# A transformer layer in one kernel: loads reordered, LayerNorm's small arithmetic moved to GpSimd, routing in nine VectorE operations a batch

## The chip, the cores and the metric

The kernel runs on one NeuronCore of a Trainium2 chip. The metric is the device time of one execution in microseconds (us), as a median over runs; a profile of one execution is read beside it. The engines are named as in the profile: PE (TensorE), DVE (VectorE), ACT (ScalarE), POOL (GpSimd), and SP, which only issues DMAs.

## The reference

Four batches of 256 tokens, 256 features each. First a cross step: `x` is normalised (LayerNorm without weights), it and the context are rounded to FP8 values with one scale per tensor (448 over the largest magnitude), multiplied, scaled back, and the mask is added as a bias. Then a mixture of experts: 16 experts of inner width 176, two per token, plus a shared expert of inner width 352.

```python
x = x + (fp8_round(layernorm(x)) @ fp8_round(ctx) + mask)      # per batch, 256 x 256 x 256
t = layernorm(x).reshape(-1, 256)                              # 1024 tokens
scores = softmax(t @ gate_w.T)                                 # 16 experts
weights, indices = top_k(scores, 2)
y = sum_e swiglu(t, w1[e], w3[e], w2[e]) * weight_of(e)        # only the two chosen experts count
z = swiglu(t, sw1, sw3, sw2)                                   # shared expert, all tokens
out = x + y + z
```

## The kernel before, in words

The 1024 tokens are 8 tiles of 128 rows, two to a batch. Everything is written out by hand: each engine has one in-order program, and semaphores are the only links between them. So the order in which a step stands in an engine's program is part of the schedule.

**Start.** SP loads `x` (four DMAs, 256 KB each), the context (two, 512 KB each), the gate, the shared expert's weights `sw` and the 16 experts' weights. In the midst of the weights it also writes blank rows over the whole table `x_slots` in DRAM (one DMA of 4144 KB from a zeroed stretch `blank`). DVE takes moments of `x` (`moments`), adds epsilon, POOL takes the power -0.5 (`root`), DVE multiplies mean by it (`shifts`), ACT normalises (`normalise`), PE transposes (`turn_y`). DVE finds the largest magnitudes of context and of normalised `x`; PE spreads them; `scales` makes the factors.

**Per batch.** ACT scales (`scale_ctx`, `scale_x`), DVE rounds in three operations each (`round_ctx`, `round_x`), PE multiplies (`attention`), DVE adds the product to `x1` (`attend`, which also waits for the mask that a DMA issued by POOL has added to `x1`), and takes moments again. POOL's `root` and ACT's `normalise` (numbers B to B+3) give `t`; PE transposes it (`turn_t`), ACT keeps it (`keep_xT`), PE makes the gate's logits (`gate_logits`).

**Routing.** `choose` finds the two largest logits of each token and makes two rows of zeros and ones over the 16 experts (`picked`, and their sum `chosen`). PE counts the tokens ahead of each (`prefix`, matmuls with a triangle and with ones). `slots` turns the count into a row number of `x_slots`; each expert has one tile of 128 rows, and a token past the 128th gets a number outside the table. POOL then scatters the rows of `t` to `x_slots` with indirect DMAs, four a batch (`place_batch`). `spill_slots` computes where the tokens beyond 128 go (15 overflow tiles), `tile_experts` which expert each overflow tile belongs to; POOL scatters those with 14 more indirect DMAs (`spill`).

**Shared expert.** In between, PE runs `shared_up(0)` to `shared_up(8)` and `shared_down(0)` to `shared_down(2)`; ACT takes the silu, DVE the product (`shared_mul`), and `add_z` adds the result to `x1`. The fourth batch's are at the end. ACT and DVE also split expert weights into a high and a low part (`split_some`, `split_lo`).

**Experts.** 31 tiles, one step each (`step`): SP loads a tile from `x_slots` (after all 16 placements have landed), PE transposes it, multiplies up, transposes, multiplies down; ACT and DVE work between; POOL scatters the result to DRAM. Then the pairs are loaded back and mixed.

The waits that the change and the prediction speak of most:

```python
def attend(b):                                       # DVE
    dve.wait_ge(mask_added[b], 16)
    dve.wait_ge(att_done, b + 1)
...
    for b in range(B):                               # DVE, in spill_slots
        dve.wait_ge(x_placed[b], 16 * 2 * TOPK)
...
    for b in range(B):                               # SP, ahead of the first expert tile
        sp.wait_ge(x_placed[b], 16 * 2 * TOPK)
```

## Time and profile before

| what | value |
|---|---|
| median of 3 runs | 176.41 us (175.15 to 177.84) |
| the profiled execution's own time | 175.57 us |
| its span in the profile | 173.8 us |
| PE busy | 126.3 us (73%), 701 matmuls |
| DVE busy | 113.5 us (65%) |
| ACT busy | 91.4 us (53%) |
| POOL busy | 76.6 us (44%) |

The span runs from the first to the last instruction of the program; the time also holds what lies around it (1.8 us here). Shares of busy time are averages over stages with different limits: up to about 80 us the engines wait for one another, after that come the expert tiles, and at the end the mixing.

### The profile page before, as it was taken

Reading aid. Unit: us, or ns where it says so; the run is one execution under the profiler, and the core shown is the slowest. Engines: PE = TensorE matmul, PEld = TensorE weight load, DVE = VectorE, ACT = ScalarE, POOL = GpSimd, SP = SyncE. Lnnn points to the kernel's source line nnn. Section 1 sums busy time; section 2 is a strip of 40 time slices with the busy share of each in tenths; the row PEclk is TensorE's granted clock in tenths of the full one; section 3 lists DMA queues with packets and bytes.
Section 4 is the critical chain, followed back from the end, with each engine's and each line's share of the span. In section 5 each row is a group of like instructions: output and inputs, shape, how many; then the busy total and the mean of one; then the engine's idle time right before and its main releaser. Section 6 shows DMA issues by size and latency. Waiting matters only on the chain.

```text
span 173.8 us, 2671 instructions
## 1 busy us (share of the span) xinstructions
PE 126.3 (73%) x701; PEld 101.2 (58%) x701; DVE 113.5 (65%) x344; ACT 91.4 (53%) x251; POOL 76.6 (44%) x96
## 2 busy tenths in 40 slices
PE   0436124694978914988999999997999999897500
PEld 0213112483766803866656667996999999875400
DVE  1778699999864663067588689789456556502394
ACT  3443498413332240097589898886576676633100
POOL 3569201118377473770004877754444455550000
PEclk9999999997899995799999999999999999999975
DMA  4999999999999414300312242474333220003923
GB/s 157 329 406 399 347 330 329 309 331 322 401 404 411 149 66 134 11 4 0 109 41 88 65 127 78 128 162 124 93 116 84 74 72 1 4 2 95 384 105 142
DMA packets 21359, 30.14 MB, mean 173 GB/s; under 512 B 7288, under 2 KB 15676, under 8 KB 21216
## 3 DMA queue, kind: packets, MB, share of 16 engines
q1 hardware_dynamic: 17328, 24.68, 41.8%
q0 software_dynamic: 4016, 5.29, 11.2%
q8 instruction: 6, 0.10, 0.2%
q14 instruction: 9, 0.07, 0.1%
HBM read 20.43 MB, written 13.33 MB: 194 GB/s over the span
## 4 chain that ended last, share of the span: by engine, by line
PE 57%; DVE 24%; issue 6%; ACT 5%; DMA 5%; POOL 1%; SPq 0%; DVEq 0%; POOLq 0%
PE bank L974 13%; PE bank L861 8%; PE bank L850 8%; PE bank L962 6%; PE bank L951 4%; PE bank L985 4%; DVE x L668 4%; DMA r<-context_dram 3%; DVE r L556 3%; PE bank L999 3%; DVE stats L518 2%; PE bank L998 2%; DVE q_xT L557 2%; PE bank L1002 2%; PE bank L1006 1%
## 5 line engine op out<-in xcount | busy, mean ns | idle before, releaser
L330 POOL DMA_INDIRECT y_pairs<-mx,ints x31 | 30.3, 979 | 39.4 <-ACT mx L494 19.7
L974 PE MATMUL bank<-w_hi,xT 128*128 (+1 forms) x92 | 24.0, 343 | 1.2 <-DVE w_hi L228 1.1
L850 PE MATMUL bank<-r,sw 128*128 128x256 f32 (+1 forms) x96 | 23.9, 404 | 0.0
L850 PEld LDWEIGHTS bank<-r,sw 128*128 128x128 f32 (+1 forms) x96 | 18.5, 199 | 3.5
L312 POOL DMA_INDIRECT x_slots<-r,ints x16 | 16.3, 1020 | 9.4 <-DVE ints L621 5.7
L225 DVE TENSOR_TENSOR w_lo<-lo_raw,w_hi 128x608 fp32r<-128x608 f32 (+1 forms) x32 | 20.3, 651 | 0.0
L861 PE MATMUL bank<-sw,h_plain 128*128 128x256 f32 (+1 forms) x48 | 13.6, 441 | 8.1 <-DVE h_plain L583 7.1
L376 ACT ACTIVATE w_hi<-lo_raw 128x608 fp32r<-128x608 f32 (+1 forms) x32 | 18.9, 593 | 0.0
L758 DVE TENSOR_TENSOR q_ctx<-q_ctx,bank 128x176 f32<-128x176 f32 x31 | 10.4, 335 | 12.7 <-ACT q_ctx L478 12.6
L324 POOL DMA_INDIRECT x_slots<-r,ints x14 | 15.2, 1087 | 6.8 <-issue 3.0
L424 ACT ACTIVATE h_plain<-bank 128x256 f32<-128x256 f32 (+1 forms) x12 | 4.6, 381 | 25.7 <-PE bank L850 25.7
L861 PEld LDWEIGHTS bank<-sw,h_plain 128*128 128x128 f32 (+1 forms) x48 | 10.3, 222 | 11.1 <-DVE h_plain L583 8.0
L974 PEld LDWEIGHTS bank<-w_hi,xT 128*128 128x128 f32 x92 | 14.9, 189 | 2.1 <-issue 1.3
L478 ACT ACTIVATE q_ctx<-bank 128x176 f32<-128x176 f32 x31 | 9.8, 316 | 12.0 <-PE bank L974 9.9
L304 POOL TENSOR_TENSOR small<-small 128x2 f32<-128x2 f32 x8 | 5.6, 703 | 23.7 <-DVE small L524 23.7
L583 DVE TENSOR_TENSOR h_plain<-h_plain,bank 128x256 f32<-128x256 f32 (+1 forms) x12 | 5.0, 418 | 15.9 <-ACT h_plain L424 15.9
L397 ACT ACTIVATE r<-x,small 128x256 f32<-128x256 f32 x16 | 8.5, 591 | 12.3 <-DVE small L529 12.3
L749 DVE TENSOR_TENSOR xT<-bank,xT 128x256 fp32r<-128x256 f32 x23 | 9.7, 423 | 8.1 <-ACT xT L473 8.0
L974 PE MATMUL bank<-w_lo,xT 128*128 (+1 forms) x46 | 14.8, 322 | 0.0
L812 PE MATMUL bank<-q_ctx,q_xT 128*128 128x256 bf16 x16 | 4.1, 414 | 12.7 <-DVE q_xT L557 12.7
L494 ACT ACTIVATE mx<-bank 128x256 f32<-128x256 f32 x31 | 11.5, 371 | 2.9 <-PE bank L999 1.8
L985 PE MATMUL bank<-ident,q_ctx 128*128 128x128 f32 x62 | 11.8, 272 | 0.4 <-DVE hT L761 0.4
(141 smaller groups left out, 299.0 us busy)
## 6 DMA issues: line engine op xcount, KB each, us to landing
lo_raw<-weights_dram SPq DMA_DIRECT2D x16, 480.0 KB, 8.5
x_slots<-lo_raw SPq DMA_DIRECT2D x1, 4144.0 KB, 26.2
xg<-x_slots SPq DMA_DIRECT2D x31, 128.0 KB, 2.1
hi_raw<-weights_dram SPq DMA_DIRECT2D x16, 128.0 KB, 8.9
lo_raw<-y_pairs SPq DMA_DIRECT2D x4, 512.0 KB, 4.9
sw<-shared_dram SPq DMA_DIRECT2D x1, 1088.0 KB, 8.7
x<-x_dram SPq DMA_DIRECT2D x4, 256.0 KB, 4.4
r<-context_dram SPq DMA_DIRECT2D x2, 512.0 KB, 6.3
```

The lines of the kernel that those rows point to most:

```text
L225: last = eng.tensor_tensor(w_lo[:, lo], lo_raw[:, lo], w_hi[:, hi].bitcast(F32), ALU.subtract)
L312: pool.indirect_dma_start(x_slots, bass.IndirectOffsetOnAxis(ap=pos_i[:, TOPK * i + k:TOPK * i + k + 1], axis=0), r1[:, i, :], None, bound ...
L324: pool.indirect_dma_start(x_slots, bass.IndirectOffsetOnAxis(ap=spill_i[:, q:q + 1], axis=0), r1[:, i, :], None, bounds_check=MAXT * P - 1 ...
L330: pool.indirect_dma_start(y_dram, bass.IndirectOffsetOnAxis(ap=dest_of[:, j:j + 1], axis=0), yo[:, j % YSLOT, :], None, bounds_check=TOPK ...
L376: last = a.activation(w_hi[:, hi0:hi0 + lo.stop - lo.start], lo_raw[:, lo], ACT.Copy)
L494: a.activation(yo[:, j % YSLOT, :], y_ps[j % 2][:, 0:D], ACT.Copy).then_inc(y_copied, 1)
L758: v.tensor_tensor(h[:, 0:INTER], gt, u_ps, ALU.mult).then_inc(h_made, 1)
L850: last = mm(up_ps[n % 2][0:m, part * S:(part + 1) * S], sw[:, w0:w0 + m], xT_all[:, b, c, :], start=(c == 0), stop=(c == DC - 1))
L861: last = mm(z_ps[:, h * D:(h + 1) * D], h_plain[0:m, sh_slot(SHK * b + k), h * P:(h + 1) * P], sw[0:m, w0:w0 + D], start=(k == 0), stop=(k ...
L962: last = mm(to, x_plain[:, n % 2, c * P:(c + 1) * P], lo_raw[:, w0:w0 + UP], start=(c == 0), stop=(c == DC - 1))
L974: last = mm(to, half[:, n % 2, c * P:(c + 1) * P], wt[:, bass.ds(e * row + c * UP, UP)], start=(q == 0), stop=(q == 3 * DC - 1))
L985: last = tr(hT_ps[:, c * P:(c + 1) * P], hbuf[:, s % 2, c * P:(c + 1) * P], ident[:, :])
```

## The change

Eight things change together.

1. SP loads all of `x` first, then the context, then writes the blank rows, and only then loads gate, `sw` and the experts.
2. LayerNorm's epsilon and the mean's product go from DVE to POOL, so `root` is four POOL operations and the DVE function `shifts` is gone.
3. The rounding of batch 1's context and of batch 1's `x` stands ahead of `attend(0)`; the moments after `attend` are a function of their own, and those of batches 2 and 3 stand behind `slots`.
4. `choose` and `slots` read logits and counts from PSUM, without copying them; the sum `chosen` is gone, `picked` is bf16 and goes to PE itself, the expert's first row comes out of the matmul (`first_bf`), and row numbers are made as integers. Nine DVE operations a batch stay of fourteen. PE's `prefix` has 5, 9, 13 and 17 small matmuls in place of 2, 4, 6 and 8.
5. ACT keeps the logits in one copy later, scales in another order, does its first weight splits later, and its `normalise(B + 3)` stands ahead of `shared_silu(2)`.
6. PE takes `shared_up(1)` to `shared_up(3)` later, and `count_all` comes behind `shared_down(1)`.
7. `spill_slots` stands between `shared_mul(6)` and `shared_mul(7)`, `tile_experts` behind `shared_mul(7)`, and the wait for the placements (`spill_ready`) behind `shared_mul(8)`.
8. `z_ps` moves to the bank of `hT_ps`, and logits and counts to two banks.

```diff
             for b in range(B):
                 sp.dma_start(x1[:, 2 * b:2 * b + 2, :]..., x_rows[b]).then_inc(x_loaded[b], 16)
-                if b % 2 == 1:
-                    h = b // 2
-                    sp.dma_start(r1[:, 4 * h:4 * h + 4, 0:D]..., ctx_rows[:, 2 * h:2 * h + 2]) \
-                        .then_inc(ctx_loaded[h], 16)
+            for h in range(2):
+                sp.dma_start(r1[:, 4 * h:4 * h + 4, 0:D]..., ctx_rows[:, 2 * h:2 * h + 2]) \
+                    .then_inc(ctx_loaded[h], 16)
+            sp.wait_ge(blank_made, 1)
+            sp.dma_start(blank_rows, blank.unsqueeze(1).broadcast_to(list(blank_rows.shape))).then_inc(blanked, 16)
             sp.dma_start(gate..., gate_in).then_inc(gate_loaded, 16)
             sp.dma_start(sw[:, :], sw_in).then_inc(sw_loaded, 16)
-            for q, e in enumerate(EXPERTS):
-                if q == BLANK_AT:
-                    sp.wait_ge(blank_made, 1)
-                    sp.dma_start(blank_rows, ...).then_inc(blanked, 16)
-                if e >= E - 2:
+            for e in EXPERTS:
+                if e == E - 2:
                     sp.wait_ge(blanked, 16)
...
             def root(n):
                 c = slice(2 * (n % B), 2 * (n % B) + 2)
                 pool.wait_ge(var_ready, n + 1)
-                g.tensor_tensor(rstd[:, c], var_eps[:, c], neghalf[:, c], ALU.pow).then_inc(rstd_ready, 1)
+                link(g.tensor_scalar(var_eps[:, c], mv[:, c, 1], LN_EPS, None, ALU.add))
+                g.tensor_scalar(shift[:, c], mv[:, c, 0], -1.0, None, ALU.mult)
+                link(g.tensor_tensor(rstd[:, c], var_eps[:, c], neghalf[:, c], ALU.pow))
+                g.tensor_tensor(shift[:, c], shift[:, c], rstd[:, c], ALU.mult).then_inc(norm_ready, 1)
...
             shared_silu(1)
-            split_some(1)
+            normalise(B + 3)
             shared_silu(2)
-            normalise(B + 3)
-            shared_silu(3)
             keep_xT(6)
             keep_xT(7)
-            shared_silu(4)
+            shared_silu(3)
             split_some(1)
-            for n in range(5, LAST_BATCH):
+            act.wait_ge(chosen_made, B)
+            a.activation(logits, logits_ps, ACT.Copy).then_inc(logits_kept, 1)
+            split_some(2)
+            for n in range(4, LAST_BATCH):
                 shared_silu(n)
                 split_some(2)
...
             def slots(b):
                 dve.wait_ge(prefix_done, b + 1)
-                if b == B - 1:
-                    dve.wait_ge(count_done, 1)
                 c = slice(2 * b, 2 * b + 2)
-                v.tensor_copy(rank[:, c, :], rank_ps[:, c, :]).then_inc(ranks_kept, 1)
-                dve.wait_ge(ranks_kept, b + 1)
-                v.tensor_scalar(away[:, c, :], rank[:, c, :], float(P), NOWHERE, ALU.is_ge, ALU.mult)
-                link(v.tensor_tensor(placed[:, c, :], rank[:, c, :], first_slot..., ALU.add))
-                link(v.tensor_tensor(placed[:, c, :], placed[:, c, :], away[:, c, :], ALU.add))
+                link(v.tensor_tensor(over[:, c, :], rank_ps[:, c, :], next_slot..., ALU.is_ge))
+                v.scalar_tensor_tensor(placed[:, c, :], over[:, c, :], NOWHERE, rank_ps[:, c, :], ALU.mult, ALU.add) \
+                    .then_inc(ranks_read, 1)
+                dve.wait_ge(ranks_read, b + 1)
                 link(v.tensor_tensor(pair_t..., placed..., picked[:, c, :, :], ALU.mult))
-                link(v.tensor_reduce(posf[:, c, :], pair_t[:, c, :, :], AX.X, ALU.add))
-                v.tensor_copy(pos_i..., posf[:, c, :]).then_inc(slots_made, 1)
+                v.tensor_reduce(pos[:, c, :], pair_t[:, c, :, :], AX.X, ALU.add).then_inc(slots_made, 1)
...
+            def spill_ready():
                 for b in range(B):
                     dve.wait_ge(x_placed[b], 16 * 2 * TOPK)
...
+            round_ctx(1)
             round_x(0)
             v.tensor_tensor(dequant, dq_x, dq_c, ALU.mult)
-            round_ctx(1)
+            round_x(1)
             attend(0)
-            round_x(1)
-            shifts(B)
+            attended_moments(0)
             round_ctx(2)
             attend(1)
+            attended_moments(1)
             round_x(2)
-            shifts(B + 1)
             choose(0)
+            round_ctx(3)
             attend(2)
             slots(0)
-            round_ctx(3)
-            shifts(B + 2)
+            attended_moments(2)
             round_x(3)
...
             turn_t(6)
             turn_t(7)
-            shared_up(3)
             gate_logits(6)
             gate_logits(7)
+            shared_up(3)
+            prefix(3)
             shared_down(0)
-            prefix(3)
-            count_all()
             shared_up(4)
             shared_up(5)
             shared_down(1)
+            count_all()
             shared_up(6)
```

Three places at which instructions move, as the programs of the two kernels have them (line, operation, output and inputs by name, shape).

The first is DVE's program around the first `attend`. `L557` and `L552` are the last of a rounding's three operations, on `q_ctx` for the context and `q_xT` for `x`; `x<-bank` is `attend`. Before:

```order
L557 SCALAR_TENSOR_TENSOR q_ctx<-mc,r 128x512
L574 SCALAR_TENSOR_TENSOR x<-bank,small,x 128x512
L518 BN_STATS stats<-x 128x6 x2
L521 BN_AGGR small<-stats 128x2 x2
L524 TENSOR_SCALAR small<-small 128x2
L555 TENSOR_SCALAR mx<-mx 128x512
L556 SCALAR_TENSOR_TENSOR r<-mx,r 128x512
L557 SCALAR_TENSOR_TENSOR q_xT<-mx,r 128x512
L529 SCALAR_TENSOR_TENSOR small<-small 128x2
L555 TENSOR_SCALAR mc<-mc 128x512
```

and after, from the rounding of the second context batch on:

```order
L552 SCALAR_TENSOR_TENSOR q_ctx<-mc,r 128x512
L550 TENSOR_SCALAR mx<-mx 128x512
L551 SCALAR_TENSOR_TENSOR r<-mx,r 128x512
L552 SCALAR_TENSOR_TENSOR q_xT<-mx,r 128x512
L686 TENSOR_TENSOR small<-small 128x1
L550 TENSOR_SCALAR mx<-mx 128x512
L551 SCALAR_TENSOR_TENSOR r<-mx,r 128x512
L552 SCALAR_TENSOR_TENSOR q_xT<-mx,r 128x512
L569 SCALAR_TENSOR_TENSOR x<-bank,small,x 128x512
L520 BN_STATS stats<-x 128x6 x2
L523 BN_AGGR small<-stats 128x2 x2
L550 TENSOR_SCALAR mc<-mc 128x512
```

Both roundings of `x` and that of the second context batch now stand ahead of the first `attend`, and the small operations `L524` and `L529` are gone from DVE.

The second is DVE's program at the end of the overflow's table. `h_plain<-h_plain,bank` is a `shared_mul`, `ints<-spillf` and `r<-r,spillf` stand behind the wait for the placements, `1x240` and `1x15` are `tile_experts`. Before:

```order
L636 TENSOR_TENSOR tables<-tables 128x224
L639 TENSOR_REDUCE spillf<-tables 128x14
L642 TENSOR_TENSOR r<-r,spillf 128x7
L643 CAST ints<-spillf 128x14
L583 TENSOR_TENSOR h_plain<-h_plain,bank 96x256
L646 TENSOR_TENSOR tables<-wide,halves 1x240
L648 TENSOR_REDUCE wide<-tables 1x15
L649 TENSOR_SCALAR ex_row<-wide 1x15
L583 TENSOR_TENSOR h_plain<-h_plain,bank 128x256
```

and after, where `L636` is what stands behind that wait:

```order
L627 TENSOR_TENSOR tables<-tables,picked 128x224
L630 TENSOR_REDUCE ints<-tables 128x14
L580 TENSOR_TENSOR h_plain<-h_plain,bank 128x256
L640 TENSOR_TENSOR tables<-wide,halves 1x240
L642 TENSOR_REDUCE wide<-tables 1x15
L643 TENSOR_SCALAR ex_row<-wide 1x15
L580 TENSOR_TENSOR h_plain<-h_plain,bank 96x256
L636 TENSOR_TENSOR r<-r,ints 128x7
```

Before, three products (`shared_mul(5)` is the 96x256 one shown) and more stand behind the wait; after, all nine shared products stand ahead of it.

The third is ACT's program around the last normalisation (`r<-x`). `r<-bank` is `keep_xT`, `h_plain<-bank` a `shared_silu`. Before:

```order
L414 ACTIVATE r<-bank 128x2x128 x2
L424 ACTIVATE h_plain<-bank 128x256
L376 ACTIVATE w_hi<-lo_raw 128x352
L381 ACTIVATE stack_hi<-hi_raw,small 128x256
L424 ACTIVATE h_plain<-bank 96x256
L397 ACTIVATE r<-x,small 128x256 x2
```

and after:

```order
L416 ACTIVATE r<-bank 128x2x128 x2
L426 ACTIVATE h_plain<-bank 128x256
L399 ACTIVATE r<-x,small 128x256 x2
L426 ACTIVATE h_plain<-bank 96x256
```

The normalisation no longer stands behind a weight split and behind the third silu, which waits for PE's `shared_up(2)`.

## Rows read from the trace of the kernel before

**Rows 1.** Chain of work that ended last: start us, us, what.

```profile
64.07 2.36 DMA x_slots<-r,ints
...
67.12 0.33 DVE h_plain L583
...
67.50 5.05 PE bank L861 x12
...
78.65 2.86 PE bank L861 x12
81.52 0.23 PE bank L951 x2
```

**Rows 2.** Stretches: length, busy us per engine (instructions), PEclk, DMA share, GB/s.

```profile
65.20:71.90 6.70, 4.41 (x10) 3.50 (x11) 1.53 (x6) 0.00 (x0) 3.09 (x4) 0.50 0.51 94
...
82.00:107.00 25.00, 24.79 (x112) 15.95 (x112) 19.55 (x45) 20.92 (x60) 11.00 (x10) 1.00 0.30 86
107.00:153.00 46.00, 44.40 (x322) 42.23 (x320) 29.59 (x82) 32.36 (x115) 23.61 (x25) 1.00 0.31 82
```

**Rows 3.** Timeline of DVE, start to first attend: start us, us, instruction, idle before.

```profile
11.76 1.21 DVE L538 TENSOR_REDUCE small<-r 128x1 f32<-128x1024 f32 x1
...
21.18 0.29 DVE L555 TENSOR_SCALAR mx<-mx 128x512 int16<-128x512 int16 x1 [1.33 <-ACT r L409]
...
22.91 0.28 DVE L555 TENSOR_SCALAR mc<-mc 128x512 int16<-128x512 int16 x1
...
24.57 0.74 DVE L574 SCALAR_TENSOR_TENSOR x<-bank,small,x 128x512 f32<-128x512 f32 x1
```

**Rows 4.** DMA issues (timeline), and size with us from issue to landing (DMA view).

```profile
3.20 0.43 SPq L240 DMA_DIRECT2D r<-context_dram  x1
...
r<-context_dram SPq DMA_DIRECT2D x1, 512.0 KB, 7.0
...
14.26 1.74 POOL L308 DMA_DIRECT2D x<-mask_dram  x1
...
x<-mask_dram POOLq DMA_DIRECT2D x1, 256.0 KB, 14.7
```

**Rows 5.** Timeline of POOL: its small operations, a placement, the first scatter.

```profile
1.55 0.18 POOL L294 TENSOR_SCALAR_AFFINE_SELECT small<-small 128x1 f32<-128x1 f32 x1
...
26.68 0.71 POOL L304 TENSOR_TENSOR small<-small 128x2 f32<-128x2 f32 x1 [8.24 <-DVE small L524]
...
62.78 0.98 POOL L312 DMA_INDIRECT x_slots<-r,ints  x1 [0.30 <-issue]
...
93.16 0.98 POOL L330 DMA_INDIRECT y_pairs<-mx,ints  x1 [14.99 <-DVE ints L771]
```

**Rows 6.** Timelines of ACT and PE: last normalisation, transposes, a shared product's matmuls.

```profile
49.55 1.08 ACT L397 ACTIVATE r<-x,small 128x256 f32<-128x256 f32 x2
...
50.96 1.89 PE L850 MATMUL bank<-r,sw 128*128 128x256 f32 x8
...
67.50 0.79 PE L861 MATMUL bank<-sw,h_plain 128*128 128x256 f32 x1 [6.19 <-DVE h_plain L583]
```

**Rows 7.** Timeline of DVE: routing of batch 0, and the overflow's table.

```profile
33.54 0.18 DVE L594 COPY kept<-bank 128x32 f32<-128x32 f32 x1
...
34.84 0.74 DVE L574 SCALAR_TENSOR_TENSOR x<-bank,small,x 128x512 f32<-128x512 f32 x1
...
36.76 0.18 DVE L613 COPY kept<-bank 128x32 f32<-128x32 f32 x1
...
38.11 0.28 DVE L555 TENSOR_SCALAR mc<-mc 128x512 int16<-128x512 int16 x1
...
60.37 0.27 DVE L624 TENSOR_TENSOR tables<-bank,wide 128x112 f32<-128x112 f32 x1
...
66.55 0.17 DVE L642 TENSOR_TENSOR r<-r,spillf 128x7 f32<-128x7 f32 x1 [2.81 <-DMA x_slots<-r,ints]
...
68.21 0.16 DVE L649 TENSOR_SCALAR ex_row<-wide 1x15 int32<-1x15 f32 x1
```

More of the change, by code:

```diff
@@ L134, in build @@
         sc_x20, sc_c20, upper, warm = (small[:, k:k + 1] for k in (65, 66, 67, 68))
-        posf = r1[:, :, D + 1:D + 1 + TOPK]
-        other = small[:, 72:72 + MAXT]
+        row_meta = r1[:, :, D:ROW].bitcast(I32)
+        pos = row_meta[:, :, 1:1 + TOPK]
         weight = small[:, 104:120].rearrange("p (i k) -> p i k", k=TOPK)
@@ L195, in build @@
         dve_link, pool_link = sem("dve_link"), sem("pool_link")
+        es.enter_context(nc.allow_low_precision(reason="sums of one slot number and zeros are whole numbers below 2**24"))
         block = es.enter_context(nc.Block())
@@ L672, in mix @@
                         link(last)
-            dve.wait_ge(x_loaded[0], 16)
-            moments(0)
-            dve.wait_ge(x_loaded[1], 16)
-            moments(1)
-            shifts(0)
-            shifts(1)
-            ctx_magnitude(0)
-            dve.wait_ge(x_loaded[2], 16)
-            moments(2)
-            dve.wait_ge(x_loaded[3], 16)
-            moments(3)
-            shifts(2)
-            shifts(3)
+            for b in range(B):
+                dve.wait_ge(x_loaded[b], 16)
+                moments(b)
+            ctx_magnitude(0)
             link(ctx_magnitude(1))
@@ L718, in _ @@
             slots(1)
+            attended_moments(3)
+            shared_mul(0)
+            choose(2)
             shared_mul(1)
-            shifts(B + 3)
-            choose(2)
+            slots(2)
             shared_mul(2)
-            slots(2)
+            choose(3)
+            slots(3)
             shared_mul(3)
-            choose(3)
             add_z(0)
-            slots(3)
-            shared_mul(4)
-            spill_slots()
-            shared_mul(5)
-            tile_experts()
-            shared_mul(6)
-            add_z(1)
             lo = iter(SPLITS)
             split_lo(v, next(lo))
+            shared_mul(4)
+            shared_mul(5)
+            add_z(1)
+            split_lo(v, next(lo))
+            shared_mul(6)
+            spill_slots()
             shared_mul(7)
-            split_lo(v, next(lo))
+            tile_experts()
             shared_mul(8)
+            spill_ready()
             link(v.memset(hbuf, 0.0))
@@ L866, in prefix @@
                 pe.wait_ge(chosen_made, b + 1)
+                if b == 0:
+                    pe.wait_ge(consts_made, 2)
+                else:
+                    pe.wait_ge(ranks_read, b)
                 i = 2 * b
[L868 to L871 removed]
+                mm(rank_ps[:, i:i + 2, :], ones_bf[0:1, :], first_bf, start=True, stop=False)
+                for k in range(TOPK):
+                    mm(rank_ps[:, i:i + 2, :], lower[:, :], picked[:, i:i + 2, k, :], start=False, stop=False)
+                    for j in range(i):
+                        mm(rank_ps[:, i:i + 2, :], ones_bf[:, :], picked[:, j:j + 1, k, :].broadcast_to([P, 2, E]), start=False, stop=False)
+                for k in range(TOPK):
+                    last = mm(rank_ps[:, i + 1, :], ones_bf[:, :], picked[:, i, k, :], start=False, stop=(k == TOPK - 1))
+                last.then_inc(prefix_done, 1)
             def count_all():
[L874 to L875 removed]
+                pe.wait_ge(ranks_read, B)
+                for q in range(TOPK * NT):
+                    last = mm(count, ones_bf[:, :], picked[:, q // TOPK, q % TOPK, :], start=(q == 0), stop=(q == TOPK * NT - 1))
                 last.then_inc(count_done, 1)
@@ L904, in _ @@
             gate_logits(5)
+            shared_up(1)
+            prefix(2)
             shared_up(2)
[L906 removed]
             turn_t(6)
             turn_t(7)
[L909 removed]
             gate_logits(6)
             gate_logits(7)
+            shared_up(3)
+            prefix(3)
             shared_down(0)
[L913 to L914 removed]
             shared_up(4)
```

127 lines of the change are left out of this document (57 added, 70 removed).

## Prediction

> **What bounds the kernel now.** I read the stretches first. From 82 to 107 us PE is busy 24.79 of 25 us, from 107 to 153 us 44.40 of 46 [rows 2]: the expert tiles are bound by PE, and nothing in the diff touches their matmuls, so they and the tail after them can only move as a whole. What the change is worth is therefore read from when the first expert tile's transposes start, 81.52 us [rows 1]. The chain of waits says what held them: the last placement's DMA starts at 64.07 and takes 2.36 us; then DVE, which sat idle for 2.81 us in the middle of the overflow's table [rows 7], makes the product that PE's `shared_down(1)` waits for [rows 1]. PE idles 6.19 us ahead of it [rows 6], and the matmuls then take 5.05 us where the next `shared_down` takes 2.86 [rows 1], because the granted clock is 0.50, the lower of its two levels (1.2 and 2.4 GHz), from 65.2 to 71.9 us [rows 2]. So the overflow's table, by a wait that the shared products do not need, costs some 6.2 us of idling and 2.2 of slow clock. Behind that stand two slower currents: DVE's in-order program up to the last batch's routing, and ACT, which starts the last normalisation only at 49.55 [rows 6].
>
> **The change, part by part.** I follow it as one schedule, with durations of before, and say what is late next.
>
> *Loads.* The context's second half was issued at 3.20 and landed 7.0 us later, at 10.2, but its magnitude started at 11.76 [rows 3, 4], since moments of batches 2 and 3 stood in the way. With `x` first these moments are over by then. The bytes ahead of the second half are the same, so it still lands at about 10.2: 1.5 us gained. The blank rows, gate, `sw` and weights swap places behind it in the queue; the sum of bytes is the same, and I price this at nothing: the first weights of the expert tiles are not needed before 70 us. Uncovered it would be a gate that lands up to 2 us late.
>
> *Roundings.* The scales of `x` follow the magnitude by the same operations, so they are ready 1.5 us earlier as well. Before, DVE then waited 1.33 us for ACT's scaled `x` until 21.18 [rows 3]; so scales were there at about 19.85, and now at 18.35. One rounding takes 1.66 us (22.91 to 24.57 [rows 3]). `round_ctx(1)` fills the wait, `round_x(0)` and `round_x(1)` follow: 18.35 + 3 x 1.66 = 23.3 for `attend(0)`, against 24.57, and with one rounding more behind it.
>
> *The mask.* `attend(1)` could start at 23.3 + 1.85 + 1.66 = 26.8. The 1.85 is an `attend` with its moments: 34.84 to 36.76, 1.92 [rows 7], less 0.07 for the epsilon. But batch 1's mask is a DMA issued by POOL, which took 14.7 us from 14.26 [rows 4], so it landed at 29.0. POOL issues it about 1 us earlier now (next paragraph). I take 28.0, with 26.8 and 29.0 as the ends. This is the wait that replaces DVE's work there.
>
> *POOL's arithmetic.* `root` gets three operations of 128x2 that no row shows on POOL. The nearest are a select on 128x1, 0.18, and the power on 128x2, 0.71 [rows 5]. With gaps of 0.1 the four cost 1.2 us at least and 3.0 at most; I take 1.4, as plain arithmetic is nearer to the select than to a power. Before, the power and the two DVE operations around it took nearly as long, with DVE's share waiting in line. `root` is done four times in a row ahead of the masks, whose issue then comes 1 us earlier than before at 1.4, but 5.4 later at 3.0; and two of the later ones (`root(6)`, `root(7)`) stand one behind the other on the path below. So each microsecond more in `root` costs up to 4 + 2 = 6 us of the start of the experts.
> The Trainium skill (GPSIMD Engine Reference, Engine selection) speaks against this move: elementwise work belongs on VectorE, as GpSimd is about twice as slow with two inputs. Doubling DVE's 0.17 or so would make `root` an estimated 1.9 us and the start of the experts 3 us later than in my sum; no row here shows it.
>
> *Routing.* `choose` took 1.30 (33.54 to 34.84 [rows 7]); without its copy (0.22 to the next start) and the sum `chosen` (0.11) it is 0.97. `slots` took 1.35 (36.76 to 38.11 [rows 7]); without copy, one addition and the cast it is 0.95. That reading PSUM costs no more, I take from the copy itself: 0.18 for 128x32 [rows 7], what such operations take from SBUF too. If each PSUM read cost 0.1 more, six a batch would give back these savings, some 1.5 us on the path.
> The Trainium skill (VectorE: DVE Perf Modes, Rules for kernel authors) advises copying out of PSUM first if many operations follow; by its cycle table a PSUM operand costs 62 cycles more, an estimated 0.06 us, and the sum would be about 1 us worse.
>
> *DVE to the last normalisation.* From `attend(1)` at 28.0: its moments to 29.85, `round_x(2)` 31.5, `choose(0)` 32.5, `round_ctx(3)` 34.15, `attend(2)` 34.9, `slots(0)` 35.85, moments 36.95. POOL's `root(6)` ends at 38.4, and placements start. Four placements of 0.98 + 0.30 [rows 5] are 5.1, then `root(7)`: 44.9, and ACT, which no longer holds `normalise(B + 3)` behind a silu that waits for PE, ends it at 46.0. Before, it ran from 49.55 to 50.6 [rows 6]. That is 4.6 us. DVE passes `choose(1)`, `attend(3)`, `slots(1)` and the last moments by 42.5, ahead of need.
>
> *PE from there.* `shared_up(2)` is just done at 46.3; the last transposes 0.6, copies by ACT and logits 1.3: 48.2. `shared_up(3)` 1.89 [rows 6]; `prefix(3)` with 17 small matmuls, 0.6: 50.7. `shared_down(0)` 2.86 [rows 1], `shared_up(4)` and `(5)` 3.8: 57.3. Before `shared_down(1)` PE waits 0.85 for ACT's two splits between silus: 58.2, then 2.86 and 0.4 for the counts: 61.4. Three more `shared_up`: 67.1.
>
> *The overflow's table.* On DVE, `shared_mul(6)` is over at 64.2. The table took 66.55 - 2.81 - 60.37 = 3.4 us [rows 7], a product 0.33 [rows 1], `tile_experts` 0.9 (from the product's end at 67.45 to 68.37 [rows 1, 7]). So: 64.2 + 3.4 + 0.35 + 0.95 + 0.35 = 69.3 for `shared_mul(8)`. PE waits 2.2 us for it instead of 6.2, and `shared_down(2)` ends at 72.1.
>
> *What hides the rest.* Placements: 38.4 + 16 x 1.28 + 1.4 = 60.3, last DMA landed at 61.4 or, in a busy queue, 63; a tile's load makes 66. The expert tiles want it at 72, so 6 us of cover. Overflow scatters start at 69.6 instead of 67.9; eight of them take 10.3 us, until 80. The first scatter of results stood 11.6 us behind the first tile (93.16 [rows 5]), so at 84: 4 us of cover.
>
> *The sum.* 81.5 - 72.1 = 9.4 us earlier. Against it I set one stretch of half clock: the idling of 2.2 us is shorter than the 6.19 that preceded the stretch before [rows 2, 6], and it may or may not lower the clock; a stretch half as long as that one, 3.3 us, costs half of itself, 1.6. And 0.3 for hand-overs between engines. Gain 7.5 us: 175.57 - 7.5 = 168.1 on the profiled execution's own time; the median of the runs is 0.84 higher, so the median would be 168.9. I take **168.5** between the two.
>
> **Rivals.**
>
> *POOL becomes the bound, and the kernel slower.* If each added operation costs what the power costs, `root` is 3.0 us: 1.6 us more, times 6, is 9.6 us, so 2.1 us slower than before, 177.7 to 178.5. It decides at 1.4 + 7.5/6 = 2.65 us per `root`. For it: the only arithmetic row on POOL is 0.71 [rows 5]. Against: the select of 0.18.
>
> *The masks hold DVE.* They land as late as before or later, because the queue that SP feeds is as full of blanks and weights. At 29.0 for batch 1 the start of the experts moves by 1 us, to 169.5; three microseconds later than that it is 172.5. For it: 14.7 us for 256 KB [rows 4].
>
> *It does not give what it says: the shared block refills.* ACT's splits, the wait for `shared_mul(8)` and two stretches of half clock take back 3.3 + 2 us: 173.5 to 174, within 2%. For it: after the change PE still waits twice in this stretch.
>
> *More than forecast.* The mask is in time (26.8) and the clock stays up: 72.1 - 1.2, so 10.6 us: 165 to 165.8.
>
> **How the numbers follow.** Forecast with masks or `root` a little off (165.8 to 171): 0.62. Masks or `root` later (171 to 172.9): 0.14. The shared block refills (to 176): 0.11. POOL bound and slower: 0.06. More: 0.07. The range of 8 in 10 is 165.3 to 173. A measurement of this kernel tells about 2% from no change (172.9 below, 179.9 above). Faster by over 2%: 0.62 + 0.14 + 0.07 = 0.83; within: 0.14, with the half of the POOL case that stays under 180; slower: 0.03.
>
> **What would show it.** In the profile after: the second context magnitude on DVE near 10.2; no idling of DVE at `attend(0)` and about 1.2 us of it at `attend(1)`, ended by the mask; POOL's added operations near 0.2 each; the last normalisation ending near 46; PE's idling before `shared_down(1)` and `shared_down(2)` at 1 and 2 us, no stretch of half clock as long as the 6.7 us of before between 45 and 75; first expert transposes between 72 and 75; from there to the end of the span 92.3 us as before. It is wrong if POOL's operations are 0.5 or more, if a mask holds `attend(1)` past 30, or if the expert stage grows by more than a microsecond.

## The result, and the profile after

The changed kernel takes 168.24 us (median of 4 runs, 166.97 to 170.67) against 175.94 us of before (175.15 to 177.84): ratio 0.957, 95% interval 0.945 to 0.970. Every ratio here leaves out runs more than 1.5% above the fastest of the same kernel, which in these four is the one of 170.67. The prediction was 168.5. The profiled execution took 167.12 us with a span of 165.4, where before it was 175.57 and 173.8; of the 8.45 us, the start of the expert tiles gives 8.17.

The chain of waits of the changed kernel (start us, us, what) answers to [rows 1]:

```profile
47.04 1.09 ACT r L399 x2
...
59.28 2.86 PE bank L850 x12
...
70.49 2.86 PE bank L850 x12
73.35 0.23 PE bank L949 x2
```

The placements' DMA is gone from the chain, both `shared_down` that had waits take 2.86 us, and the first expert transposes start at 73.35 instead of 81.52. On PE's timeline (idle time before, and what ended it, in brackets) the two waits that are left stand here; the first was 6.19 us long in [rows 6]:

```profile
59.28 2.86 PE L850 MATMUL bank<-sw,h_plain 128*128 128x256 f32 x12 [0.92 <-DVE h_plain L580]
70.49 2.86 PE L850 MATMUL bank<-sw,h_plain 128*128 128x256 f32 x12 [2.67 <-DVE h_plain L580]
```

Stretches of the changed kernel (columns as in [rows 2]): the shared block, and the two stretches that answer to the expert tiles' in [rows 2], taken as far behind the experts' start, give or take 0.1 us:

```profile
65.00:71.00 6.00, 3.33 (x16) 2.40 (x15) 5.50 (x19) 6.00 (x14) 0.00 (x0) 1.00 0.51 90
...
73.80:98.80 25.00, 24.76 (x111) 15.96 (x112) 19.54 (x45) 20.96 (x60) 17.43 (x17) 1.00 0.32 88
98.80:144.80 46.00, 44.04 (x322) 42.16 (x320) 29.97 (x82) 31.64 (x113) 23.98 (x25) 1.00 0.30 82
```

PEclk is 1.00 throughout the shared block, and the expert tiles are as busy as before: they moved as a whole. From their start to the end of the span it is 92.05 us, before 92.28.

DVE's start (timeline) answers to [rows 3] and to routing in [rows 7]:

```profile
9.18 1.22 DVE L533 TENSOR_REDUCE small<-r 128x1 f32<-128x1024 f32 x1 [1.64 <-DMA r<-context_dram]
10.93 1.22 DVE L533 TENSOR_REDUCE small<-r 128x1 f32<-128x1024 f32 x1 [0.53 <-DMA r<-context_dram]
...
24.18 0.75 DVE L569 SCALAR_TENSOR_TENSOR x<-bank,small,x 128x512 f32<-128x512 f32 x1
...
28.84 0.75 DVE L569 SCALAR_TENSOR_TENSOR x<-bank,small,x 128x512 f32<-128x512 f32 x1 [1.20 <-DMA x<-mask_dram]
...
32.26 0.26 DVE L592 MAX8 top<-bank 128x8 f32<-128x16 f32 x2
...
33.14 0.29 DVE L550 TENSOR_SCALAR mc<-mc 128x512 int16<-128x512 int16 x1
```

The magnitudes wait for the context now and no longer stand behind moments of `x`, `attend(0)` follows without idling, and `attend(1)` waits 1.20 us for its mask. `choose(0)` is 0.88 us long (32.26 to 33.14).

POOL's timeline answers to [rows 5]: root(3), the masks' issue, root(6) and the first placement.

```profile
9.28 0.22 POOL L303 TENSOR_SCALAR small<-small 128x2 f32<-128x2 f32 x1
9.58 0.22 POOL L304 TENSOR_SCALAR small<-small 128x2 f32<-128x2 f32 x1
9.76 0.71 POOL L305 TENSOR_TENSOR small<-small 128x2 f32<-128x2 f32 x1
10.55 0.19 POOL L306 TENSOR_TENSOR small<-small 128x2 f32<-128x2 f32 x1
...
12.57 5.21 POOL L310 DMA_DIRECT2D x<-mask_dram  x4
...
37.48 0.22 POOL L303 TENSOR_SCALAR small<-small 128x2 f32<-128x2 f32 x1 [4.35 <-DVE small L523]
37.79 0.51 POOL L304 TENSOR_SCALAR small<-small 128x2 f32<-128x2 f32 x1
38.26 1.25 POOL L305 TENSOR_TENSOR small<-small 128x2 f32<-128x2 f32 x1
39.59 0.28 POOL L306 TENSOR_TENSOR small<-small 128x2 f32<-128x2 f32 x1
40.40 1.15 POOL L314 DMA_INDIRECT x_slots<-r  x1 [0.54 <-issue]
```

Two lengths of the same four operations: root(3) takes 1.46 us (9.28 to 10.74), root(6) 2.39 (37.48 to 39.87). Roots 0 to 3 and 7 are of the first kind, 4 to 6 of the second. DVE's timeline beside root(6) has the two operations of `round_x(3)` that read two tensors in SBUF:

```profile
37.53 0.69 DVE L551 SCALAR_TENSOR_TENSOR r<-mx,r 128x512 f32<-128x512 bf16 x1
38.25 0.69 DVE L552 SCALAR_TENSOR_TENSOR q_xT<-mx,r 128x512 bf16<-128x512 bf16 x1
```

POOL's operation of 37.79 began while the first ran and ended at 38.30, just behind its end at 38.22; the power of 38.26 began with the second, which ended at 38.94, and took 0.54 us more than the 0.71 of root(3).

### The profile page after: what moved, and what is told of

It is laid out like the page before. It is cut to its first block, busy times and chain, and to the rows that moved or that the text cites. A ratio compares the mean times of both kernels' runs of the same rounds, so it can differ in the third digit from the quotient of the medians.

```text
span 165.4 us, 2731 instructions
## 1 busy us (share of the span) xinstructions
PE 127.0 (77%) x733; PEld 100.7 (61%) x733; DVE 108.0 (65%) x307; ACT 92.4 (56%) x252; POOL 84.7 (51%) x122
## 4 chain that ended last, share of the span: by engine, by line
PE 49%; DVE 16%; DMA 11%; POOL 9%; issue 7%; ACT 6%; DVEq 0%; POOLq 0%; ACTq 0%
PE bank L972 12%; DMA x<-mask_dram 9%; PE bank L850 7%; PE bank L837 6%; PE bank L960 5%; DVE x L662 4%; PE bank L949 4%; PE bank L985 3%; POOL small L305 3%; ACT w_hi L378 2%; POOL x_slots L314 2%; PE bank L999 2%; DMA x<-x_dram 2%; PE bank L1002 2%; PE bank L1006 1%
## 5 line engine op out<-in xcount | busy, mean ns | idle before, releaser
L326 POOL DMA_INDIRECT x_slots<-r,ints x14 | 15.7, 1125 | 12.6 <-DVE r L636 8.6
L837 PEld LDWEIGHTS bank<-r,sw 128*128 128x128 f32 (+1 forms) x96 | 18.0, 193 | 3.3
L314 POOL DMA_INDIRECT x_slots<-r x16 | 15.9, 997 | 5.3 <-issue 5.3
L480 ACT ACTIVATE q_ctx<-bank 128x176 f32<-128x176 f32 x31 | 9.8, 317 | 12.7 <-PE bank L972 10.6
L850 PE MATMUL bank<-sw,h_plain 128*128 128x256 f32 (+1 forms) x48 | 11.4, 386 | 4.6 <-DVE h_plain L580 3.6
L850 PEld LDWEIGHTS bank<-sw,h_plain 128*128 128x128 f32 (+1 forms) x48 | 8.8, 189 | 6.9 <-DVE h_plain L580 4.4
L949 PE MATMUL bank<-ident,xg 128*128 128x128 f32 x62 | 12.1, 279 | 0.1
L960 PE MATMUL bank<-lo_raw,x_plain 128*128 128x352 f32 x32 | 10.9, 463 | 0.3 <-ACT x_plain L475 0.3
## 6 DMA issues: line engine op xcount, KB each, us to landing
lo_raw<-weights_dram SPq DMA_DIRECT2D x16, 480.0 KB, 10.6
x_slots<-lo_raw SPq DMA_DIRECT2D x1, 4144.0 KB, 20.7
sw<-shared_dram SPq DMA_DIRECT2D x1, 1088.0 KB, 22.7
```

What stands on the lines that cost most here:

```text
L314: pool.indirect_dma_start(x_slots, bass.IndirectOffsetOnAxis(ap=pos[:, i, k:k + 1], axis=0), r1[:, i, :], None, bounds_check=MAXT * P - 1, ...
L326: pool.indirect_dma_start(x_slots, bass.IndirectOffsetOnAxis(ap=spill_i[:, q:q + 1], axis=0), r1[:, i, :], None, bounds_check=MAXT * P - 1 ...
L837: last = mm(up_ps[n % 2][0:m, part * S:(part + 1) * S], sw[:, w0:w0 + m], xT_all[:, b, c, :], start=(c == 0), stop=(c == DC - 1))
L850: last = mm(z_ps[:, h * D:(h + 1) * D], h_plain[0:m, sh_slot(SHK * b + k), h * P:(h + 1) * P], sw[0:m, w0:w0 + D], start=(k == 0), stop=(k ...
L949: last = tr(xT_ps[n % 2][:, c * P:(c + 1) * P], xg[:, n % XSLOT, c * P:(c + 1) * P], ident[:, :])
L960: last = mm(to, x_plain[:, n % 2, c * P:(c + 1) * P], lo_raw[:, w0:w0 + UP], start=(c == 0), stop=(c == DC - 1))
```

## The experiments

The times below are medians, with the ratio to the kernel before as it ran beside them; the start of the expert tiles is that of the chain (before 81.52, after 73.35). Of the variants of the changed kernel, only three differ from it by more than the intervals: the table back, and the two that put the gains together, against the changed kernel run beside them. What the others show is read from one profile each. The changed kernel itself has two profiles, and in them `shared_down(2)` starts at 70.49 and 70.99, so a difference of half a microsecond between two profiles shows little.

**The order alone, on the kernel before.**

```diff
-spill_slots(); shared_mul(5); tile_experts(); shared_mul(6); ...
+shared_mul(5); ...; shared_mul(6); spill_slots(); shared_mul(7)
+tile_experts(); ...; shared_mul(8); spill_ready()
```

> The kernel before with one part of the change alone: the overflow's table behind `shared_mul(6)`, its tile numbers behind `shared_mul(7)`, and the wait for the placements behind `shared_mul(8)`. My theory: the order is worth about 5.5 us of the 8.2 and the other parts, by an earlier last normalisation, about 2.5; so the expert tiles start at 75.5 to 76.5 us (81.5 before, 73.35 after), no stretch of half clock in the shared products, 0.965 to 0.972 of the time before. First rival, that the earlier loads, roundings and routing give most of it and the placements' wait only hides behind them: start at 79 or later, 0.985 or more. Second rival, that the order alone gives all of it: start at 73.5 to 74.5, 0.955.

172.82 us, ratio 0.977 (0.963 to 0.992), start 78.92: 2.6 us of the 8.17. My theory and the second rival gave too much; the start is close to the first rival's, but not for its reason, as PE's timeline shows:

```profile
63.09 2.86 PE L865 MATMUL bank<-sw,h_plain 128*128 128x256 f32 x12 [0.92 <-DVE h_plain L583]
...
74.37 4.55 PE L865 MATMUL bank<-sw,h_plain 128*128 128x256 f32 x12 [3.24 <-DVE h_plain L583]
```

The wait of 6.19 us did go, as the order was meant to do. Back came idling of 3.24 us ahead of `shared_down(2)`, and a half clock in it (4.55 us where 2.86 is the length at 1.0: 1.69 us). Without the half clock the order alone would have given an estimated 4.3.

**The table back, on the changed kernel.**

```diff
-shared_mul(6); spill_slots(); shared_mul(7); tile_experts(); shared_mul(8); spill_ready()
+shared_mul(4); spill_slots(); spill_ready(); shared_mul(5); tile_experts(); shared_mul(6)
                                                    PE: count_all() behind shared_down(0)
```

> The changed kernel with the overflow's table, its counts and the wait for the placements back where they stood before. My theory: DVE waits in front of the wait's products until the last placement has landed (64.1 us in the changed kernel), PE idles some 5 us ahead of `shared_down(1)` and then runs a stretch at the lower clock: the expert tiles start at 78.5 to 79.5 us, 5 to 6 us later than in the changed kernel, ratio to before 0.985 to 0.99. Rival, that the placements come early enough in the changed kernel for the wait to cost little: start at 75 or 76, ratio to before 0.965 to 0.97. The clock apart: if the idling comes back and the clock stays at 1.0, the start is 2 us earlier than my figure.

173.17 us, ratio 0.987 (0.978 to 0.997), start 78.61: inside my theory's interval. PE's timeline shows the old picture again, idling and half clock:

```profile
64.90 4.75 PE L850 MATMUL bank<-sw,h_plain 128*128 128x256 f32 x12 [5.90 <-DVE h_plain L580]
```

DVE's timeline shows how much of this idling the placements themselves give; the rest is the table that stands ahead of `shared_mul(5)` again:

```profile
64.35 0.17 DVE L636 TENSOR_TENSOR r<-r,ints 128x7 int32<-128x7 int32 x1 [2.58 <-DMA x_slots<-r]
```

All else in the change without the order is thus worth 2.9 us of start, the order behind all else 5.3, and the order alone 2.6. In these profiles the two halves give more together than apart: apart, each leaves the shared block a stretch of half clock, which the first profile of the changed kernel doesn't have. Its second profile (below) has one and starts the expert tiles at 75.35; against that gain of 6.2 us the halves, 5.5 together, nearly add up. Of the 2.9 us the place of the last normalisation gives some 0.9 (below). The roundings ahead of `attend(0)` and the shorter routing were not run alone, so their shares stay open.

**The layer norm's small arithmetic back on DVE.**

```diff
 root(n) on POOL:  -add, mult, pow, mult   +pow
 DVE:              +epsilon behind bn_aggr, +shifts(n), one operation each
```

> The changed kernel with the layer norm's small arithmetic (epsilon, shift) back on DVE; POOL keeps the power alone. My theory: on POOL these three operations lengthen each root from 0.7 to 1.5 us and to 2.4 us beside DVE's roundings, ahead of the masks and of the placements; without them the masks are issued 1.5 to 2 us earlier, root(6) and root(7) together take 1.5 to 2 us less of POOL, and DVE pays 0.1 to 0.2 us for each of eight: the last normalisation ends 1 to 2 us earlier than the changed kernel's 48.1 and the expert tiles start 1 to 2 us earlier than its 73.35; ratio to before about 0.948. Rival, that the move to POOL gains, since DVE's in-order program is the path and DVE's shift now has to wait for POOL's power: the start 0.5 to 1.5 us later than in the changed kernel, ratio 0.962 to 0.966.

166.76 us, ratio 0.948 (0.937 to 0.958). The start is 73.30, which neither theory gave, but up to `shared_down(2)` my theory's mechanism is there. Of this kernel, ACT's last normalisation, and `shared_down(2)` on PE:

```profile
44.25 1.08 ACT L396 ACTIVATE r<-x,small 128x256 f32<-128x256 f32 x2
```

```profile
68.89 4.41 PE L861 MATMUL bank<-sw,h_plain 128*128 128x256 f32 x12 [2.68 <-DVE h_plain L584]
```

The normalisation starts 2.8 us earlier than the 47.04 of the changed kernel, `shared_down(2)` 1.6 us earlier (70.49), the wait for batch 1's mask is gone; then 1.55 us are lost to a stretch of half clock that the changed kernel's profile didn't have. By these places the move to POOL cost time; the times alone don't show it, as the two intervals overlap. The Trainium skill (GPSIMD Engine Reference, Engine selection) advises VectorE for elementwise work, and this run agrees: the epsilon and the shift took 0.17 and 0.15 us on DVE, 0.22 and two of about 0.2 on POOL. That is not the whole loss: root(6) takes 0.69 us here and 2.39 in the changed kernel, where it also waits beside DVE. Some 0.8 us of the difference are the added operations, as in root(7), which runs beside no rounding (0.72 and 1.50), and some 0.9 the waiting.

**`choose(1)` ahead of `round_x(3)`.**

```diff
-round_x(3); choose(1)
+choose(1); round_x(3)
```

> The changed kernel with `choose(1)` ahead of `round_x(3)` on DVE. In the changed kernel root(4), root(5) and root(6) on POOL took 2.4 us against 1.5 of the others, and beside each DVE ran the two operations of a rounding that read two tensors in SBUF (0.69 us each). My theory: a POOL operation that starts while such an operation runs waits for its end; with `choose(1)` in that place root(6) takes 1.4 to 1.6 us, placements begin at 39.4 to 39.7 us (40.40 before this edit), and root(7), the last normalisation and the start of the expert tiles come 0.6 to 0.9 us earlier than 47.0, 48.1 and 73.35. Rival, that the long roots have a cause of POOL's own or of the DMA traffic: root(6) stays above 2.2 us and the start within 0.3 us.

167.75 us, ratio 0.948 (0.939 to 0.957). POOL's timeline, root(6) and the first placement:

```profile
37.80 0.22 POOL L303 TENSOR_SCALAR small<-small 128x2 f32<-128x2 f32 x1 [5.07 <-DVE small L523]
38.11 0.22 POOL L304 TENSOR_SCALAR small<-small 128x2 f32<-128x2 f32 x1
38.29 0.76 POOL L305 TENSOR_TENSOR small<-small 128x2 f32<-128x2 f32 x1
39.12 0.34 POOL L306 TENSOR_TENSOR small<-small 128x2 f32<-128x2 f32 x1
39.94 1.21 POOL L314 DMA_INDIRECT x_slots<-r  x1 [0.48 <-issue]
```

Root(6) takes 1.66 us instead of 2.39; its last operation, which began while the rounding's ran (38.72 to 39.41 on DVE), is again the longer one. From root to placement it is 2.14 us instead of 2.92. Root(6) itself began 0.3 us later in this run, so placements began at 39.94, past the theory's 39.7, and the last normalisation (46.63) and `shared_down(2)` (70.08) gained 0.4 us, less than its 0.6 to 0.9; the start of 74.63 has a half clock (4.55 us) in it. What DVE does beside POOL sets the length of a root: that is shown, and the rival is out.

The Trainium skill (SBUF — State Buffer, SBUF: two separate sides) has a rule for it: DVE and GpSimd share a pair of ports under a lock, and whichever of a DVE operation with two SBUF inputs and a GpSimd operation that reads SBUF starts first keeps the other out for its whole length. The waiting of POOL agrees. The other direction doesn't show here, and the measurement decides: with the arithmetic on DVE, root(6)'s power ran from 36.97 to 37.66 and the rounding's operation began at 37.06 and took its usual 0.69. POOL's timeline and DVE's of that kernel:

```profile
36.97 0.69 POOL L303 TENSOR_TENSOR small<-small 128x2 f32<-128x2 f32 x1 [6.47 <-DVE small L523]
```

```profile
37.06 0.69 DVE L555 SCALAR_TENSOR_TENSOR r<-mx,r 128x512 f32<-128x512 bf16 x1
```

**The masks issued first.**

```diff
+add_mask(b) for all b     (ahead of the iotas)
 iotas ...
-add_mask(b) for all b
```

> The changed kernel with POOL issuing the masks ahead of the constants that only routing reads, at about 10.7 us where it issued them at 12.57. My theory: batch 1's mask, which ended DVE's idling of 1.20 us ahead of `attend(1)` in the changed kernel, lands 1 to 2 us earlier; that idling goes, and the expert tiles start 0.7 to 1.2 us earlier than 73.35. Rival, that the transfers in the queues and not the issue set when a mask lands: the idling stays above 0.8 us and the start within 0.3 us of 73.35.

168.66 us, ratio 0.961 (0.952 to 0.970), start 74.15. The idling at `attend(1)` is gone (28.33), yet nothing is gained. DVE's timeline shows the wait that took its place, at `choose(0)`:

```profile
33.05 0.26 DVE L592 MAX8 top<-bank 128x8 f32<-128x16 f32 x2 [1.27 <-PE bank L822]
```

Its chain runs from `attended_moments(0)` through root(4), 2.4 us on POOL beside `round_ctx(2)`, the normalisation, transposes and logits. From `attend(0)` to `choose(0)` it is 8.08 us, as in the changed kernel (24.18 to 32.26). The mask's wait lay beside a path of the same length; my theory had the mechanism right and its worth wrong. The rival did not come either: the idling is gone, and the start is 0.80 us later because `attend(0)` is 0.79 later (24.97), behind a context that landed later in this run (second magnitude at 11.76). With the arithmetic on DVE the same distance is 7.51 us (24.05 to 31.56).

**The table behind `shared_mul(5)`.**

```diff
 shared_mul(5)
+spill_slots(); tile_experts()
 ...
-(both behind shared_mul(6) and shared_mul(7))       PE: count_all() behind shared_down(0)
```

> The changed kernel with the overflow's table and tile numbers on DVE behind `shared_mul(5)` and its counts on PE behind `shared_down(0)`; the wait for the placements stays behind `shared_mul(8)`. My theory: DVE idles there while PE runs `shared_down(1)` and the three `shared_up` after it, so the table is free, PE's idling ahead of `shared_down(2)` falls from 2.67 us to about 0.9 as ahead of `shared_down(1)`, no half clock in it: the expert tiles start at 71.3 to 71.9 us against 73.35. Rival, that the table there holds `shared_mul(6)` and so `shared_up(8)`: idling moves to before `shared_up(8)` and the start is at 73 or later.

166.57 us, ratio 0.946 (0.938 to 0.954), start 72.45. PE's timeline:

```profile
69.59 2.86 PE L850 MATMUL bank<-sw,h_plain 128*128 128x256 f32 x12 [0.92 <-DVE h_plain L580]
```

The idling is 0.92 as forecast. The start is 0.6 us later than the theory's interval; `attend(1)` already stood 0.75 us later (29.59), behind a mask that landed later in this run. None of its four runs is above 167.42.

**The last normalisation behind `shared_silu(2)`.**

```diff
-normalise(B + 3); shared_silu(2)
+shared_silu(2); normalise(B + 3)
```

> The changed kernel with ACT's last normalisation back behind `shared_silu(2)`, which waits for PE's `shared_up(2)`. My theory: in the changed kernel root(7) ends at 47.0 and the silu's products are done about 1 us before or after that, so ACT is held by the silu's own two operations only: last normalisation 0.5 to 1.5 us later, the expert tiles start at 74 to 75 us. Rival: PE's order holds everything, and the start does not move (73.2 to 73.6).

169.61 us, ratio 0.965 (0.956 to 0.974). The normalisation starts at 48.03 and `shared_down(2)` at 71.40, 0.99 and 0.91 us later: my theory. The start of 75.88 is later than that again, since `shared_down(2)` took 4.48 us.

**The loads in the old order.**

```diff
-x of all batches, both context halves, blank rows, gate, sw, weights
+x, x, context half, x, x, context half, gate, sw, weights of 4, blank rows, weights
```

> The changed kernel with the loads in the order of before: each half of the context behind two batches of `x`, the blank rows behind four experts' weights. My theory: the halves of the context land as early or earlier than in the changed kernel, the blank rows later, which nothing waits for before 70 us; DVE's moments of batches 2 and 3 now wait for `x`. The second magnitude starts within 0.7 us of 10.93 and the expert tiles start within 0.6 us of 73.35. Rival, that the load order carries what I gave it (1.5 us): the second magnitude and the start 1 to 2 us later.

170.21 us, ratio 0.960 (0.950 to 0.969), start 76.82. DVE waits 2.35 us for `x` ahead of the moments of batch 2, then both magnitudes run without a wait from 9.53 to 11.84 (12.15 in the changed kernel). Only the masks are issued later (13.62), and `attend(1)` starts at 29.20, 0.36 late. On the path the loads are worth some 0.4 us at most, not 1.5, and that is within the spread: in the ten profiles with the changed load order the second magnitude starts between 10.34 and 11.76. The rest of this run's lateness is clock: 3.66 us for the `shared_up` at 50.13, 4.14 for `shared_down(2)`. So the start missed the theory's 0.6 us by the clock, and not by the rival's loads.

Of the kernel before, DVE's timeline has another reason why the second magnitude started at 11.76:

```profile
11.69 0.16 DVE L529 SCALAR_TENSOR_TENSOR small<-small 128x2 f32<-128x2 f32 x1 [0.74 <-POOL small L304]
```

DVE's own `shifts` waited for POOL's root(3) just ahead of it. With that operation on POOL and the loads in the old order it starts at 10.6, so the gain there does not need the new load order.

**The changed kernel again, and two that put the gains together.** The second has the table behind `shared_mul(5)` and the arithmetic on DVE; the third adds `shared_up(6)` ahead of `shared_down(1)` on PE.

```diff
 third:  shared_up(5)
+shared_up(6)
 shared_down(1)
-shared_up(6)
```

> The changed kernel itself, for its own spread beside the next two. PE's idling of 2.67 us ahead of `shared_down(2)` was followed by the granted clock of 1.0 in two kernels that share this order and by a stretch of the lower level in three, where `shared_down(2)` took 4.4 to 4.55 us instead of 2.86. My theory: the same kernel has both, its times fall in groups near 167.0 and 168.5 to 169.5 us, and the ones with the higher mean granted clock are the short ones. Rival: one clock and one time for the kernel, the groups come from another cause.

> The changed kernel with the overflow's table behind `shared_mul(5)` and the layer norm's small arithmetic back on DVE, both together. My theory: the two gains are in different stretches and add up; the last normalisation ends near 45.4 us, PE's idling ahead of `shared_down(2)` is 0.9 us, no stretch of the lower clock: the expert tiles start at 70.0 to 71.0 us and the time is 163.5 to 165, 0.93 to 0.94 of before. Rival, that the placements, now needed 2 us earlier, hold the wait behind `shared_mul(8)` or the first tile's load: the start stays at 72 or later.

> As the kernel with the table behind `shared_mul(5)` and the layer norm's arithmetic on DVE, and besides it PE runs `shared_up(6)` ahead of `shared_down(1)`, so that the matmuls of the next block cover the silu and the product that `shared_down(1)` waits for. My theory: the idling of 0.92 us there goes, the start of the expert tiles comes 0.7 to 0.9 us earlier than in that kernel. Rival, that it only moves to the next `shared_up`, whose bank then waits for `shared_mul(6)` behind the table on DVE: the start within 0.3 us.

The changed kernel: 169.29 us, ratio 0.962 (0.954 to 0.970). Its profile has the half clock, in PE's timeline and in the stretch:

```profile
70.99 4.37 PE L850 MATMUL bank<-sw,h_plain 128*128 128x256 f32 x12 [2.67 <-DVE h_plain L580]
```

```profile
71.00:77.00 6.00, 5.75 (x19) 4.43 (x20) 2.75 (x6) 1.16 (x3) 4.29 (x4) 0.72 0.05 9
```

Its ten runs, with the mean granted clock of each:

```
clock 0.977           166.97 167.12 167.85
clock 0.968 to 0.970  168.91 169.12 169.35 169.46
clock 0.960 to 0.962  170.42 170.67 171.22
```

So one kernel has both clocks behind the same idling of 2.67 us: my theory. The stretch is 1.51 us in the `shared_down(2)` of this profile (4.37 less 2.86), and the first two groups' means, 167.3 and 169.2, are 1.9 apart. No run of the last group has a profile. The profile of the kernel with the old load order, at a mean clock of 0.961, has two such stretches (3.66 and 4.14 us, above); that the last group is of this kind is likely and not shown.

The table and the arithmetic together: 165.01 us, ratio 0.940 (0.934 to 0.946), start 71.33. That is faster than the kernel before and than the changed one: its interval lies below that of the changed kernel run beside it. PE's timeline, and the end of the last normalisation (46.63, 48.13 in the changed kernel):

```profile
59.35 2.86 PE L861 MATMUL bank<-sw,h_plain 128*128 128x256 f32 x12 [0.92 <-DVE h_plain L584]
68.47 2.86 PE L861 MATMUL bank<-sw,h_plain 128*128 128x256 f32 x12 [0.92 <-DVE h_plain L584]
```

```profile
45.55 1.08 ACT L396 ACTIVATE r<-x,small 128x256 f32<-128x256 f32 x2
```

The normalisation is 1.3 us later than with the arithmetic alone (44.25): in both, ACT takes it up right behind `shared_silu(1)`, which waits for PE, and PE was later here. The two gains add up in part, and the start is 0.3 us behind the theory's interval. The rival is out: `spill_ready` ran right behind `shared_mul(8)`. All six runs lie between 164.14 and 165.84, at 0.974 to 0.983 of the clock.

With `shared_up(6)` first: 165.08 us, ratio 0.941 (0.935 to 0.947), start 70.97. The idling ahead of `shared_down(1)` is gone and stands elsewhere:

```profile
65.22 1.97 PE L848 MATMUL bank<-r,sw 128*96 128x256 f32 x8 [1.11 <-DVE h_plain L584]
```

That is `shared_up(8)`, whose bank waits for `shared_mul(6)` behind the table: the rival. Its start is 0.36 us earlier, and its last normalisation was 0.48 earlier already.

## Why the prediction was right, and where its steps were not

The forecast of 168.5 held, by its main cause: the shared products no longer wait for the placements, nor `shared_mul(5)` and `shared_mul(6)` for the table. From the expert stage on nothing changed. Three steps on the way there missed (the loads, the price of the mask, POOL's arithmetic); what they cost was covered by the allowance for the clock. That the number came within 0.3 us is partly luck.

- **The loads.** "1.5 us gained" was 0.83 at the second context magnitude (11.76 to 10.93). "It still lands at about 10.2" is the part that failed. At `attend(0)` 0.4 us were left (24.57 to 24.18, predicted 23.3), none in the second profile of the changed kernel (24.61), and the old load order showed that on the path it is no more than that. The gain at the magnitude can come without the new load order, as `shifts` had held it too. The gate, which I feared 2 us late, was far later and still hidden (below).
- **The mask.** 28.0 with a wait of 1.2 us was forecast; it was 28.84 with 1.20. But the price of "1 us" for a mask that is later or in time was wrong: with the masks in time, logits behind root(4) ended last.
- **POOL's arithmetic.** 0.22, 0.22 and 0.19 us for the three operations: the sum's 1.4 us was 1.46 to 1.51 where DVE did not run a rounding beside it. What the sum left out is the waiting: 2.4 us for roots 4, 5 and 6. This is the step that failed by most. Root(6) was to end at 38.4 and ended at 39.87, 0.5 us by a later start and 0.9 by the waiting; with 0.54 us of issue that the sum hadn't either, placements started 2.0 us late, and root(7) (47.00, predicted 44.9) and the last normalisation (48.13, predicted 46.0) carried it on. The cause that the rival "POOL becomes the bound" named, added operations as dear as the power, did not come (0.2 us against 0.71), and 2.4 us stayed below its 2.65. Against the arithmetic on DVE the move cost 1.6 us of `shared_down(2)`.
- **Routing.** 0.97 and 0.95 us were forecast for `choose` and `slots`; 0.88 and 0.83 came out. Reading PSUM cost no more: the two `MAX8` took 0.25 us from the copy in the kernel with the old routing, 0.26 from PSUM here. The Trainium skill's advice to copy out first (VectorE: DVE Perf Modes, Rules for kernel authors) would have cost the copies here and gained 0.01 us a pair.
- **PE.** Waits of 0.85 and 2.2 us were 0.92 and 2.67. `shared_down(2)` was to end at 72.1 and ended at 73.35, 1.25 us late, less than the normalisation's 2.1. Most of the difference lies right behind the normalisation: its end to `shared_up(3)` was reckoned at 2.2 us and took 1.5 (48.13 to 49.63), as the transposes began at 47.69, before its end.
- **The clock.** I set 1.6 us against one stretch of half clock, and 0.3 for hand-overs. In the profiled execution there was no such stretch, so 1.9 us that weren't needed covered the 1.25. The size of the term was near: 1.51 us in the second profile. Whether it falls due differs from run to run, and the median of all ten (169.2) lies above the first four's.
- **Cover.** The overflow's scatters started at 71.29 and the first scatter of results at 85.00 (forecast 69.6 and 84). The last placement's wait didn't hold DVE: `spill_ready` ran right behind `shared_mul(8)`.

Of "what would show it", the half clock gone, the mask's wait and the expert stage came as written; the second magnitude near 10.2 (10.93) and the last normalisation near 46 did not, and the forecast's own warning, POOL's operations at 0.5 us or more, came true in three of the eight roots without turning the sign.

## What to carry to other kernels

Move a wait to behind the work that doesn't need it, and look for what is next in the same engine's program: here the table could stand one product earlier still, where DVE was idle, for another 1.8 us of PE's idling. Before small arithmetic goes to an engine that looks idle, read what its neighbour runs at the same moment; quiet durations don't price it. And when a wait vanishes without a gain, as the mask's, compare the distance between two fixed points with that of the kernel before: it shows the second path of equal length.

## What the runs showed of the hardware

POOL operations of 128x2 (0.2 to 0.7 us) that began while a DVE operation with two SBUF inputs ran ended behind it: 0.51 instead of 0.22 us, 1.25 instead of 0.71. A power that began 0.09 us ahead of such an operation took 0.69 and did not lengthen it (0.69, as ever).

The granted clock fell to its lower level in some executions of one and the same program and not in others, behind the same 2.67 us of idling on PE. With both of PE's waits at 0.92 us (the table behind `shared_mul(5)`, with and without the arithmetic on DVE) the mean clock was 0.973 to 0.983 in all ten runs, and neither profile has a stretch of half clock in the shared block. Which idling lowers the clock stays open beyond that.

A gate of 16 KB and the 1,088 KB of `sw`, issued behind the blank rows, landed 20.7 and 22.7 us after their issue, where before it was 6.7 and 8.7; nothing on the path waited for them.
